# Gate and up products of a float layer: two products of 256 columns made one of 512

### Which function is being tuned?

```python
xn = _layernorm(x, axis=-1)
# float layer: _L0_attn_ref
approx_out = ...   # projection, distance and six Taylor terms
ffn_out = jax.nn.silu(xn @ ffn_gate_w.T) * (xn @ ffn_up_w.T) @ ffn_down_w.T
s = approx_out + ffn_out
# integer layer: _L0_ffn_ref
hidden = jax.nn.silu(xn @ (gate_t * gate_s[:, None]).T) * (xn @ (up_t * up_s[:, None]).T)
g = _silu(hidden @ (down_t * down_s[:, None]).T)
x = x + s * g
```

### What was edited?

In the float layer, the four products with w_hi and x_hi and the four with w_hi and x_lo become four of 512 columns, with both parts of x side by side. The bank's first half then holds w_hi*x_hi, to which the pass with w_lo is added, and its second half w_hi*x_lo. For gate and for up, ScalarE copies the second half to SBUF and VectorE adds the first. SiLU then reads that sum in SBUF, and VectorE multiplies the two sums in another instruction. s_free of a float unit comes from the up sum. The integer layer is computed as before.

```diff
--- before.py
+++ after.py
@@ -76,8 +76,9 @@
         xrow = sb("xrow", [P, RT, H], F32)
         xn = sb("xn", [P, RT, H], F32)
         res = xn
-        xhi = sb("xhi", [P, KT, ROWS], F32R)
-        xlo = sb("xlo", [P, KT, ROWS], F32R)
+
+        xparts = sb("xparts", [P, KT, 2, ROWS], F32R)
+        xhi, xlo = xparts[:, :, 0, :], xparts[:, :, 1, :]
         xhi16 = sb("xhi16", [P, KT, ROWS], F16)
         xlo16 = sb("xlo16", [P, KT, ROWS], F16)
         bn = sb("bn", [P, RT, 6], F32)
@@ -170,6 +171,10 @@
         s_gate = sem("s_gate")
         s_up = sem("s_up")
         s_silu = sem("s_silu")
+        s_glow = sem("s_glow")
+        s_ulow = sem("s_ulow")
+        s_gsum = sem("s_gsum")
+        s_hidden = sem("s_hidden")
         s_free = sem("s_free")
         s_hhi = sem("s_hhi")
         s_hlo = sem("s_hlo")
@@ -320,18 +325,34 @@
                 coming = ORDER[u + 2] if u + 2 < UNITS else None
                 if u == UNIT_A[0]:
                     act.wait_ge(s_scales, 2)
-                act.wait_ge(s_gate, u + 2)
-                act.activation(sg[:, u % 2, :], banks(u)[0][:, 0:ROWS], ACT.Silu,
-                               scale=vecs[:, GSC + NTH[u]:GSC + NTH[u] + 1] if ORDER[u] == "A" else 1.0).then_inc(s_silu, 1)
+                if ORDER[u] == "A":
+                    act.wait_ge(s_gate, u + 2)
+                    act.activation(sg[:, u % 2, :], banks(u)[0][:, 0:ROWS], ACT.Silu,
+                                   scale=vecs[:, GSC + NTH[u]:GSC + NTH[u] + 1]).then_inc(s_silu, 1)
+                else:
+
+                    act.wait_ge(s_gate, u + 2)
+                    act.activation(sg[:, u % 2, :], banks(u)[0][:, ROWS:2 * ROWS], ACT.Copy).then_inc(s_glow, 1)
                 if coming == "B":
                     weights_high(u + 2, 0)
-                act.wait_ge(s_free, u + 2)
+                if ORDER[u] == "A":
+                    act.wait_ge(s_free, u + 2)
+                else:
+                    act.wait_ge(s_gsum, NTH[u] + 1)
+                    act.activation(sg[:, u % 2, :], sg[:, u % 2, :], ACT.Silu).then_inc(s_silu, 1)
+                    act.wait_ge(s_up, u + 2)
+                    if u >= 2:
+                        act.wait_ge(s_hlo, u - 1)
+                    act.activation(h32[:, u % 2, :], banks(u)[1][:, ROWS:2 * ROWS], ACT.Copy).then_inc(s_ulow, 1)
+                    if coming == "B":
+                        weights_high(u + 2, 1)
+                    act.wait_ge(s_hidden, NTH[u] + 1)
                 if u >= HB:
                     act.wait_ge(s_down, u - HB + 1)
                 act.activation(hhi[:, u % HB, :], h32[:, u % 2, :], ACT.Copy).then_inc(s_hhi, 1)
                 if coming == "A":
                     integers_down(u + 2)
-                if coming == "B":
+                if coming == "B" and ORDER[u] == "A":
                     weights_high(u + 2, 1)
                 if u < SPLIT:
                     weights_high(u, 2)
@@ -380,6 +401,11 @@
                 dve.wait_ge(s_whi[p], b + 1)
                 dve.tensor_tensor(wlo[:, b % WB, part], raw[:, u % RAW, part], whi[:, b % WB, part].bitcast(F32),
                                   ALU.subtract).then_inc(s_wlo[p], 1)
+
+            def gate_sum(u):
+                dve.wait_ge(s_gate, u + 2)
+                dve.wait_ge(s_glow, NTH[u] + 1)
+                dve.tensor_tensor(sg[:, u % 2, :], banks(u)[0][:, 0:ROWS], sg[:, u % 2, :], ALU.add).then_inc(s_gsum, 1)
 
             def integers(u):
                 a = NTH[u]
@@ -446,6 +472,7 @@
             weights_low(0, 1)
             local_out()
             weights_low(1, 0)
+            gate_sum(0)
             weights_low(1, 1)
             dve.wait_ge(s_vec, 16)
             for scales in (slice(GSC, GSC + JA), slice(USC, USC + JA)):
@@ -454,11 +481,21 @@
 
             for u in range(UNITS):
                 coming = ORDER[u + 2] if u + 2 < UNITS else None
+                following = ORDER[u + 1] if u + 1 < UNITS else None
+                up_bank = banks(u)[1]
                 dve.wait_ge(s_up, u + 2)
-                dve.wait_ge(s_silu, u + 1)
-                dve.scalar_tensor_tensor(out=h32[:, u % 2, :], in0=banks(u)[1][:, 0:ROWS],
-                                         scalar=vecs[:, USC + NTH[u]:USC + NTH[u] + 1] if ORDER[u] == "A" else 1.0,
-                                         in1=sg[:, u % 2, :], op0=ALU.mult, op1=ALU.mult).then_inc(s_free, 1)
+                if ORDER[u] == "A":
+                    dve.wait_ge(s_silu, u + 1)
+                    dve.scalar_tensor_tensor(out=h32[:, u % 2, :], in0=up_bank[:, 0:ROWS],
+                                             scalar=vecs[:, USC + NTH[u]:USC + NTH[u] + 1],
+                                             in1=sg[:, u % 2, :], op0=ALU.mult, op1=ALU.mult).then_inc(s_free, 1)
+                else:
+                    dve.wait_ge(s_ulow, NTH[u] + 1)
+                    dve.tensor_tensor(h32[:, u % 2, :], up_bank[:, 0:ROWS], h32[:, u % 2, :], ALU.add)\
+                        .then_inc(s_free, 1)
+                    dve.wait_ge(s_free, u + 2)
+                    dve.wait_ge(s_silu, u + 1)
+                    dve.tensor_tensor(h32[:, u % 2, :], h32[:, u % 2, :], sg[:, u % 2, :], ALU.mult).then_inc(s_hidden, 1)
                 if u == 0:
                     for n in range(2):
                         dve.wait_ge(s_xhi16, n + 1)
@@ -473,6 +510,8 @@
                     .then_inc(s_hlo, 1)
                 if coming == "B":
                     weights_low(u + 2, 1)
+                    if following == "B":
+                        gate_sum(u + 1)
                 if u < SPLIT:
                     weights_low(u, 2)
                 if coming == "B" and u + 2 >= SPLIT:
@@ -483,6 +522,8 @@
                     term(TERM_AFTER[u])
                 if u in FUSE_AFTER:
                     fuse_low(FUSE_AFTER[u])
+                if coming != "B" and following == "B":
+                    gate_sum(u + 1)
 
             dve.wait_ge(s_ds, 16)
             dve.wait_ge(s_down, UNIT_A[-1] + 1)
@@ -518,6 +559,11 @@
                     ins = pe.matmul(bank[:, 0:ROWS], w[:, k * P:(k + 1) * P], rows[:, k, :],
                                     start=(first and k == 0), stop=(final and k == KT - 1))
                 return ins
+
+            def both_parts(bank, w):
+                for k in range(KT):
+                    pe.matmul(bank[:, :], w[:, k * P:(k + 1) * P], xparts[:, k, :, :].rearrange("p i r -> p (i r)"),
+                              start=(k == 0), stop=False)
 
             def some(bank, w, rows, k, first=False, final=False):
                 return pe.matmul(bank[:, 0:ROWS], w[:, k * P:(k + 1) * P], rows[:, k, :], start=first, stop=final)
@@ -549,13 +595,11 @@
                 pe.wait_ge(s_plo, 1)
                 times(projection, llo[:, PROJECTION], xhi, final=True).then_inc(s_up, 1)
                 pe.wait_ge(s_whi[0], 1)
-                times(gate, whi[:, 0, GATE], xhi, first=True)
-                times(gate, whi[:, 0, GATE], xlo)
-                pe.wait_ge(s_whi[1], 1)
-                times(up_bank, whi[:, 0, UP], xhi, first=True)
+                both_parts(gate, whi[:, 0, GATE])
                 pe.wait_ge(s_wlo[0], 1)
                 times(gate, wlo[:, 0, GATE], xhi, final=True).then_inc(s_gate, 1)
-                times(up_bank, whi[:, 0, UP], xlo)
+                pe.wait_ge(s_whi[1], 1)
+                both_parts(up_bank, whi[:, 0, UP])
                 pe.wait_ge(s_wlo[1], 1)
                 times(up_bank, wlo[:, 0, UP], xhi, final=True).then_inc(s_up, 1)
 
@@ -575,12 +619,10 @@
                 else:
                     hi, lo = whi[:, n % WB, :], wlo[:, n % WB, :]
                     pe.wait_ge(s_wlo[0], n + 1)
-                    times(gate, hi[:, GATE], xhi, first=True)
-                    times(gate, hi[:, GATE], xlo)
+                    both_parts(gate, hi[:, GATE])
                     times(gate, lo[:, GATE], xhi, final=True).then_inc(s_gate, 1)
                     pe.wait_ge(s_wlo[1], n + 1)
-                    times(up_bank, hi[:, UP], xhi, first=True)
-                    times(up_bank, hi[:, UP], xlo)
+                    both_parts(up_bank, hi[:, UP])
                     times(up_bank, lo[:, UP], xhi, final=True).then_inc(s_up, 1)
 
             def down_passes(u):
```

### Where does the old version spend its time?

The page is one execution under the profiler, slowest core; times in us unless marked ns, Lnnn a source line. Parts: engine busy times, 40 slices in busy tenths (PEclk is TensorE's granted clock), DMA queues, the critical chain, the costliest instruction groups (busy, mean ns, idle before and its releaser), DMA issues.

```text
span 104.3 us, 1888 instructions; the slowest of 8 cores (103.5 to 104.3 us)
## 1 busy us (share of the span) xinstructions
PE 99.2 (95%) x689; PEld 85.4 (82%) x689; DVE 72.3 (69%) x153; ACT 52.9 (51%) x114; POOL 5.9 (6%) x15
## 2 busy tenths in 40 slices
PE   5999969999999999999999999999999999999980
PEld 4759969978978988898789898889887889888870
DVE  0596789729983997985795965497577796512571
ACT  5185775619444649654863773646556734230000
POOL 2092700000000000000000000000000000000000
PEclk9999999999999999999999999999999999999999
DMA  2978999999999999999999999996000000000202
GB/s 37 288 155 231 284 348 306 324 324 347 338 313 325 295 324 331 343 310 349 336 329 349 321 333 335 338 310 224 39 0 0 6 0 0 3 0 0 101 7 94
DMA packets 6344, 22.67 MB, mean 217 GB/s; under 512 B 832, under 2 KB 1344, under 8 KB 6336
## 3 DMA queue, kind: packets, MB, share of 16 engines
q1 hardware_dynamic: 6336, 22.57, 67.4%
HBM read 22.04 MB, written 0.52 MB: 216 GB/s over the span
## 4 chain that ended last, share of the span: by engine, by line
PE 83%; DMA 10%; DVE 1%; SPq 1%; ACT 1%; issue 0%; DVEq 0%
PE gate L518 24%; PE turned L608 24%; PE up L518 24%; DMA raw<-in_wB 7%; PE turned L616 7%; DMA xrow<-in_x 3%; PE up L616 1%; PE gate L616 1%; SPq L214 1%; DVE wlo L381 1%; PE turned L624 1%; ACT whi L292 1%; DVE late L493 0%; SPq L220 0%; DVE xn L508 0%
## 5 line engine op out<-in xcount | busy, mean ns | idle before, releaser
L381 DVE TENSOR_TENSOR wlo<-raw,whi 128x512 fp32r<-128x512 f32 x30 | 19.8, 686 | 6.6 <-ACT whi L292 6.3
L331 ACT ACTIVATE hhi<-h 128x256 fp32r<-128x256 f32 x24 | 10.0, 417 | 24.3 <-DVE h L459 24.2
L292 ACT ACTIVATE whi<-raw 128x512 fp32r<-128x512 f32 x30 | 17.7, 620 | 5.5 <-DMA raw<-in_wB 5.4
L608 PE MATMUL turned<-wdown,hhi 128*128 128x512 f32 x28 | 11.7, 417 | 0.0
L608 PE MATMUL turned<-wdown,hlo 128*128 128x512 f32 x28 | 11.0, 393 | 0.0
L459 DVE SCALAR_TENSOR_TENSOR h<-up,vecs,sg 128x256 f32<-128x256 f32 x14 | 6.7, 481 | 6.0 <-PE up L518 4.9
L472 DVE TENSOR_TENSOR hlo<-h,hhi 128x256 fp32r<-128x256 f32 x24 | 10.0, 418 | 1.0 <-ACT hhi L331 1.0
L389 DVE TENSOR_SCALAR wint<-raw 128x1024 f16<-128x1024 int32 x14 | 9.6, 683 | 0.0
L285 ACT ACTIVATE wdown<-raw 128x512 fp32r<-128x512 int32 x14 | 8.6, 617 | 0.0
L518 PE MATMUL gate<-xhi,wint 128*128 128x256 f16 x56 | 8.5, 275 | 0.0
L518 PE MATMUL up<-xlo,wint 128*128 128x256 f16 x56 | 8.4, 273 | 0.0
(11 more groups left out here) (122 smaller groups left out, 189.5 us busy)
## 6 DMA issues: line engine op xcount, KB each, us to landing
raw<-in_wA SPq DMA_DIRECT2D x14, 768.0 KB, 13.1
raw<-in_wB SPq DMA_DIRECT2D x7, 768.0 KB, 12.8
raw<-in_wB SPq DMA_DIRECT2D x9, 256.0 KB, 8.1
fraw<-in_wfuse SPq DMA_DIRECT2D x3, 512.0 KB, 16.3
xrow<-in_x SPq DMA_DIRECT2D x2, 256.0 KB, 3.1
lraw<-in_wlocal SPq DMA_DIRECT2D x2, 128.0 KB, 3.3
lraw<-in_wlocal SPq DMA_DIRECT2D x1, 256.0 KB, 5.4
fraw<-in_wfuse SPq DMA_DIRECT2D x1, 256.0 KB, 11.7
```

Of the source, the lines that this page charges most:

```text
L292: act.activation(whi[:, b % WB, PARTS[p]], raw[:, u % RAW, PARTS[p]], ACT.Copy).then_inc(s_whi[p], 1)
L331: act.activation(hhi[:, u % HB, :], h32[:, u % 2, :], ACT.Copy).then_inc(s_hhi, 1)
L381: dve.tensor_tensor(wlo[:, b % WB, part], raw[:, u % RAW, part], whi[:, b % WB, part].bitcast(F32), ALU.subtract).then_inc(s_wlo[p], 1)
L608: ins = pe.matmul(acc[i][:, :], h[:, u % HB, i * P:(i + 1) * P], w, start=(n == 0 and p == 0), stop=(last and p == len(passes) - 1))
```

### How fast was the old version?

| what | value |
|---|---|
| time, 3 runs | 106.48, 119.53, 119.65 us (median 119.53) |
| profiled execution | 106.08 us; span of its slowest core 104.3 us |
| spans of the 8 cores | 103.5 to 104.3 us |
| TensorE busy | 99.2 us (95%), 689 products |
| VectorE busy | 72.3 us (69%), 153 instructions |
| ScalarE busy | 52.9 us (51%), 114 instructions |
| PEclk (granted TensorE clock) | 0.9 or more of full speed in every slice |
| chain that ended last | PE 83%, DMA 10% |

### What did the forecast say?

The prediction took TensorE, running without a gap, to bound the kernel; -0.6 (width) + 0.9 (unit 4) + 1.2 (unit 6) + 1.0 (later waits) = +2.5 us on 106.48 gave 109.0 us, range 106.5 to 112.0 us.

### Faster or slower?

Slower: a run takes 2.5% more time than it did.

The changed kernel took 109.04, 109.06 and 110.28 us, the kernel before 106.32, 106.48 and 106.81 us. Each kernel also has runs near 120 us, in which cores of one or both dies show a lower granted clock; they are left out of all times and ratios from here on. The ratio is 1.0251 with a 95% interval of 1.0178 to 1.0324: the change makes the kernel about 2.7 us slower, and whether by more than 2% these runs leave open.

The account below looks back on a forecast made before the run.

Parts of the forecast that it names:

- a gain by the width: TensorE's gate and up products: a wide product at 227 ns replaces two narrow at 235, 80 pairs giving back about 0.6 us.
- the first stall: Start of unit 4: its high part queues behind unit 2's SiLU and up copy, the low part ends late, TensorE loses 0.9 us.
- late waits: Later groups float, integer, integer: 9.6 us of TensorE against about 9.4 of VectorE, perhaps 1 us more in small waits.
- TensorE is bound without a gap: Where the change acts, TensorE bounds the kernel and runs without a gap.
- Unit 6's integers, with 1.2 us of slack, will be 1.2 us late: VectorE's conversion before unit 6: done near 33.9 us against a TensorE at 32.7, costing another 1.2 us.
- The sum: Whole kernel: -0.6 + 0.9 + 1.2 + 1.0 = +2.5 us on 106.48, giving 109.0 us.
- slower by over 2%: Whole kernel: the outcome of a slowdown above 2%, given chance 0.58; within 2% had 0.37, faster by over 2% 0.05.

Follow-up runs that it names:

- TensorE's part alone: The kernel before with 512-column products into the whole bank, ScalarE and VectorE still reading only the first half: median 105.98 us, ratio 1.0014.

### Why the prediction came close in its total, and which of its terms failed

The main cause of the measured outcome: the sums of the halves, and VectorE's wait for ScalarE between them, stand in VectorE's queue ahead of the conversions of the weights for unit u+2, in the early stretch where VectorE has no slack. TensorE waits three times, at units 2, 4 and 6. Its stretch from unit 1 to unit 6 takes 19.1 us, against 17.2 in the profiled run of the kernel before and 17.0 where no weights come late. With the copies and sums alone, and narrow products, that stretch is 19.1 us as well and the kernel takes 108.4 us against 105.9 (ratio 1.0238, interval 1.0205 to 1.0271); with the wide products alone it is 17.0 us and the ratio 1.0014. With the conversions moved ahead and the same work it is 17.6 us: 1.5 of the 2.1 us are gone.

Three terms of the forecast failed: a gain by the width, the first stall (its cause, and where the loss begins), and late waits. Its steps one by one:

- **TensorE is bound without a gap, so any wait shows in the time.** Right. The 2.1 us of the early waits are not made good later: from unit 6 to the last product TensorE takes 69.48 us after the change and 69.50 before.
- **Two narrow products cost 235 ns, a wide one 227, which gives back 0.6 us.** Wrong. The term was mis-sized because the 227 ns were read from the Taylor products, which have other operands, and not from like ones. The wide products of this change take 0.94 us for four, 235 ns each, as much as two of 117. TensorE's part alone gave a ratio of 1.0014 (0.9995 to 1.0032): no gain. The Trainium skill, "TensorE: Matmul & The Clock Gate", section "Back-to-back issue gap", gives an isolated warm product a gap of the columns over 2.4 per ns plus 2.5 ns. An estimate from that page of the Trainium skill is 218 ns for the pair and 216 for the wide one, 0.2 us in all over 80 pairs. For a sustained stream the same section of the Trainium skill states about 131 ns for a product of 512 columns. The trace shows 235 ns for the pair and for the wide one, so the measurement decides against all of these.
- **Unit 4 comes 0.9 us late, since unit 2's SiLU and copy queue behind a weight transfer that lands at 22.97.** Unit 4 was late, but not by this cause. In the changed kernel the high part ran at 22.09 us without a wait for its transfer; even before, the other seven cores had it at 21.82 to 22.61. What came late first was unit 2, where the prediction had no stall at all, and that cost 0.74 us (3.54 us from unit 1 to unit 2 in place of 2.80). VectorE began unit 2's first low part 4.1 us after unit 1's (16.76 against 12.70) where it had been 3.0 us (16.50 against 13.48), since unit 0's two sums now lie between, with VectorE hardly idle, and TensorE could start only at 17.59. Unit 4 then lost 0.52 us more. Together that is 1.26 us in place of 0.9.
- **Unit 6's integers, with 1.2 us of slack, will be 1.2 us late.** Right in mechanism, too large in size. They were done at 33.0 us instead of 30.6, and TensorE lost 0.8 us. VectorE stood idle for 0.82 us while ScalarE worked through SiLU and copy, which is the 0.8 us that the forecast put there. The forecast's own figures (30.6, and 1.5, 0.4, 0.8 and 0.4 on top) add up to 33.7 and not to its 33.9, so the term should have been 1.0.
- **Another 1.0 us in small waits in the later groups.** Wrong. There is none: TensorE waits for nothing after the start of unit 6. The estimate set 9.4 us of VectorE against 9.6 us of TensorE in a group and took the small difference for a risk. It went by the densest group of the kernel before, 8.82 of 9.5 us (with two operations of 0.4 us that is 9.6, not 9.4); the next group had 7.28 of 9.57. After the change VectorE was busy for 8.11 of 9.57 us in each of the first two such groups. That a slip, once made, also leaves TensorE further behind VectorE is likely, but it is argued and not measured by itself. With units 0, 1, 2 and 4 computed as before, six units carried all of the added work and the kernel took 105.78 and 106.04 us, as fast as the one before.
- **The sum.** -0.6 + 0.9 + 1.2 + 1.0 gave +2.5 us; TensorE's stretch grew by 0 + 1.3 + 0.8 + 0 = 2.1 us over 17.0, and the ratio of 1.0251 is 2.7 us. The total agreed by luck: a gain that did not exist, a stall that was overlooked and late waits that never came cancelled. The rest between TensorE's stretch and the ratio lies within the ratio's interval of 1.9 to 3.5 us. Part of it is that the slowest core sets the time: three cores needed 19.4 to 19.7 us over the stretch, and in the run of 110.28 us one core was slowed in start-up. The chance of 0.58 for "slower by over 2%" is neither borne out nor refuted, as the interval begins at 1.0178.

### What carries over to other kernels?

When an engine's result has to go to a second engine and back, look at what stands behind the hand-over in the first one's queue: work for later units that needs nothing of it belongs ahead of it or in its gap, and that alone gave back 1.5 of 2.1 us here. Price a new instruction by rows with like operands and not by a neighbour of the same width. To know whether a wait repeats, compare the helpers' time with TensorE's for more than one group of units: here VectorE had 8.1 us of work against 9.6, and TensorE, 2.1 us behind, lost nothing more.

### What did the runs show of the hardware?

A product of 512 columns with float weights costs as much as two of 256 with the same weights: eight narrow ones took 0.93 us, four wide ones 0.94, although the wide form loads the weights half as often.

Core 1 of the profiled execution lost over 2 us before unit 1. Its windows (us; busy us of PE, PEld, DVE, ACT, POOL; PEclk, DMA share, GB/s):

```profile
8.00:9.00 1.00, 0.44 (x2) 0.24 (x3) 1.00 (x2) 0.09 (x2) 0.65 (x2) 1.00 1.04 332
9.00:10.00 1.00, 0.80 (x6) 0.60 (x5) 0.38 (x2) 0.65 (x2) 1.00 (x2) 1.00 1.02 260
...
11.00:12.00 1.00, 1.00 (x6) 1.00 (x6) 0.80 (x2) 0.99 (x2) 0.60 (x3) 0.50 1.05 303
12.00:13.00 1.00, 1.00 (x7) 1.00 (x6) 0.77 (x2) 1.00 (x3) 1.00 (x1) 0.50 0.98 295
```

TensorE was busy for 0.44 and 0.80 of two microseconds, waiting for VectorE and GpSimd, and then its granted clock stood at 0.50, that is 1.2 GHz, from 11 to 13 us. Unit 1 began at 16.52 us there, at 13.7 to 14.7 us on the other cores. Core 4 had 0.65 and 0.80 in the same two windows and kept its full clock, so the rows do not say what decides it. The copies and sums of the halves did not start it, since ScalarE's first copy of a half ran on this core only at 15.32 us. The kernel before shows the like: in one execution of 107.17 us a core had a mean granted clock of 0.984 and a span of 105.4 us, the seven others 103.4 to 104.3.
